# One of four state pairs read out on TensorE from turned states; VectorE makes a wide a in even tiles only

### What is the reference?

```python
def longhorn_scan(xc, dtv, k, q, dt_b, Dp):
    def step(S, inp):
        x_t, dt_t, k_t, q_t = inp
        d = jax.nn.sigmoid(dt_t + dt_b)
        k2 = k_t * k_t
        d = d / (1.0 + d * jnp.sum(k2, -1, keepdims=True))
        S = S * (1.0 - d[:, :, None] * k2[:, None, :]) + (d * x_t)[:, :, None] * k_t[:, None, :]
        y_t = jnp.einsum('bdn,bn->bd', S, q_t) + Dp * x_t
        return (S, y_t)
    ...
y = longhorn_scan(xc, dtv, k, q, dt_head_b, D_param)
y = y * jax.nn.silu(z)
h_red = y @ reduce_w.T
```

### Which lines change?

For pair 1 of every tile (`TURNED = 1`) GpSimd no longer multiplies the states by q. TensorE turns each of the two states, four blocks of 128 x 128, into the feeding bank; ScalarE copies the bank to `st_turned`; TensorE then multiplies each turned block by a diagonal matrix of q into the bank y, after the tile's other pairs. GpSimd makes these diagonals once a chunk. VectorE makes the wide a of pair 0 in even tiles only, and GpSimd makes it in odd tiles. The gated tile is written over zg instead of a buffer of its own, yg.

```diff
-    POOL_A = PAIRS_N - 1
+    TURNED = 1
...
-        yg = s.sb("yg", [D, CH])
+        q_diag, st_turned = (s.sb(x, [D, 2, NCH, D]) for x in ("q_diag", "st_turned"))
...
+        by_dve = lambda n: n % (2 * PAIRS_N) == 0
+        dve_as = lambda n: n // (2 * PAIRS_N) + 1
+        pool_as = lambda n: n + 1 - dve_as(n)
+        product = lambda n: n // PAIRS_N * (PAIRS_N - 1) + n % PAIRS_N - (n % PAIRS_N > TURNED)
...
+                def make_diagonals(c):
+                    pool.wait_ge(qq_loaded[TURNED], 32 * (c + 1))
+                    if c:
+                        pool.wait_ge(S["turned_added"], c * NT)
+                    for j in range(2):
+                        i_ = nc.gpsimd.tensor_tensor(q_diag[:, j], qq[:, 2 * TURNED + j, :].rearrange("p (x t) -> p x t", t=D),
+                                                     ident[:].unsqueeze(1).broadcast_to([D, NCH, D]), ALU.mult)
+                    i_.then_inc(S["q_diag_ready"], 1)
...
                 for n in range(N):
                     k, p = n // PAIRS_N, n % PAIRS_N
-                    if p != 2 and n + 2 < N:
+                    if n + 2 < N and not by_dve(n + 2):
                         make_a(n + 2)
-                    pool.wait_ge(S["st_ready"], 2 * n + 2)
...
+                    if p != TURNED:
+                        multiply(n)
+                    elif k % NT == 0:
+                        make_diagonals(k // NT)
...
+                def turn_state(k, j):
+                    n = k * PAIRS_N + TURNED
+                    pe.wait_ge(S["st_ready"], 2 * n + j + 1)
+                    pe.wait_ge(S["taken"], turn_at[k, j] - 1)
+                    for x in range(NCH):
+                        mm = nc.tensor.transpose(feed_ps[:, x * D:x * D + D], st[n % ST][:, j, x * D:x * D + D], ident[:])
+                    mm.then_inc(S["fed"], 1)
+
+                def add_turned(k):
+                    pe.wait_ge(S["q_diag_ready"], k // NT + 1)
+                    for j in range(2):
+                        pe.wait_ge(S["taken"], turn_at[k, j])
+                        for x in range(NCH):
+                            mm = nc.tensor.matmul(y_ps[:, k % 2, x * D:x * D + D], st_turned[:, j, x, :], q_diag[:, j, x, :],
+                                                  start=False, stop=(j == 1), skip_group_check=True)
+                    mm.then_inc(S["turned_added"], 1)
...
+                    if p == TURNED:
+                        turn_state(k, 0)
+                        return
+                    if p == TURNED + 1:
+                        turn_state(k, 1)
+                    pe.wait_ge(S["qs_ready"], product(n) + 1)
...
+                    if p == PAIRS_N - 1:
+                        add_turned(k)
...
+                def keep_turned(k, j):
+                    if k:
+                        act.wait_ge(S["turned_added"], k)
+                    act.wait_ge(S["fed"], turn_at[k, j])
+                    nc.scalar.activation(flat(st_turned[:, j]), feed_ps[:], ACT.Copy).then_inc(S["taken"], 1)
...
+                    if p > TURNED:
+                        keep_turned(k, p - TURNED - 1)
...
                     if n >= ST:
-                        dve.wait_ge(S["qs_ready"], n - ST + 1)
+                        if (n - ST) % PAIRS_N == TURNED:
+                            dve.wait_ge(S["fed"], turn_at[(n - ST) // PAIRS_N, 1])
+                        else:
+                            dve.wait_ge(S["qs_ready"], product(n - ST) + 1)
...
                 def gate_tile(k):
-                    dve.wait_ge(S["y_ready"], PAIRS_N * (k + 1))
+                    dve.wait_ge(S["y_ready"], (PAIRS_N - 1) * (k + 1))
+                    dve.wait_ge(S["turned_added"], k + 1)
                     dve.wait_ge(S["taken"], z_at[k])
-                    if k:
-                        dve.wait_ge(S["red_ready"], k)
-                    V.tensor_tensor(yg[:], y_ps[:, k % 2, :], zg[k % 2][:], ALU.mult).then_inc(S["yg_ready"], 1)
+                    V.tensor_tensor(zg[k % 2][:], y_ps[:, k % 2, :], zg[k % 2][:], ALU.mult).then_inc(S["yg_ready"], 1)
...
                     if p == PAIRS_N - 1 and k + 1 < TILES:
-                        make_a(n + 1)
+                        if by_dve(n + 1):
+                            make_a(n + 1)
                         make_dx(k + 1)
```

More of the change, by code:

```diff
@@ L2371, in longhorn_scan @@
             "zero_carry fed taken dt_ready sig_ready gate_ready dx_ready dve_a_ready pool_a_ready "
-            "a1_ready b_ready st_ready carry_ready qs_ready y_ready yg_ready red_ready red_stored").split()}
+            "a1_ready b_ready st_ready carry_ready qs_ready q_diag_ready y_ready turned_added yg_ready red_ready red_stored").split()}
         flat = lambda ap: ap.rearrange("p a b -> p (a b)")
@@ L2382, in refills @@
             return out
-        row_at, z_at, feeds = {}, {}, 0
+        by_dve = lambda n: n % (2 * PAIRS_N) == 0
+        dve_as = lambda n: n // (2 * PAIRS_N) + 1
+        pool_as = lambda n: n + 1 - dve_as(n)
+        product = lambda n: n // PAIRS_N * (PAIRS_N - 1) + n % PAIRS_N - (n % PAIRS_N > TURNED)
+        row_at, z_at, turn_at, feeds = {}, {}, {}, 0
         for p in range(PAIRS_N):
@@ L2395, in longhorn_scan @@
                 z_at[n // PAIRS_N] = feeds
+            if n % PAIRS_N > TURNED:
+                feeds += 1
+                turn_at[n // PAIRS_N, n % PAIRS_N - TURNED - 1] = feeds
         with nc.Block() as block:
@@ L2409, in _ @@
                         fetch_keys(sp, broadcast, c, p)
-                        sp.wait_ge(S["qs_ready"], n + 1)
+                        if p == TURNED:
+                            sp.wait_ge(S["q_diag_ready"], c)
+                        else:
+                            sp.wait_ge(S["qs_ready"], product(n) + 1)
                         fetch_queries(sp, broadcast, c, p)
@@ L2426, in make_a, with multiply @@
                                             ALU.mult).then_inc(S["pool_a_ready"], 1)
+                def make_diagonals(c):
[6 more added lines that the diff above has]
+                    i_.then_inc(S["q_diag_ready"], 1)
+                def multiply(n):
+                    k, p, m = n // PAIRS_N, n % PAIRS_N, product(n)
+                    pool.wait_ge(S["st_ready"], 2 * n + 2)
+                    if k % NT == 0:
+                        pool.wait_ge(qq_loaded[p], 32 * (k // NT + 1))
+                    if m >= QS:
+                        pool.wait_ge(S["y_ready"], m - QS + 1)
+                    nc.gpsimd.tensor_tensor(qs[m % QS][:], st[n % ST][:], qq[:, 2 * p:2 * p + 2, :],
+                                            ALU.mult).then_inc(S["qs_ready"], 1)
                 make_a(1)
@@ L2454, in project_dt @@
                     if k:
-                        pe.wait_ge(S["dve_a_ready"], k)
+                        pe.wait_ge(S["dve_a_ready"], dve_as(PAIRS_N * (k - 1)))
                         pe.wait_ge(S["dx_ready"], k)
@@ L2464, in reduce_tile @@
                         pe.wait_ge(S["red_stored"], c)
-                    nc.tensor.matmul(red_ps[:], w_red[:, i, :], yg[:], start=(i == 0),
+                    nc.tensor.matmul(red_ps[:], w_red[:, i, :], zg[k % 2][:], start=(i == 0),
                                      stop=(i == NT - 1)).then_inc(S["red_ready"], 1)
+                def turn_state(k, j):
[13 more added lines that the diff above has]
+                    mm.then_inc(S["turned_added"], 1)
                 def read_out(n):
@@ L2473, in read_out @@
                             pe.wait_ge(S["yg_ready"], k - 1)
-                        nc.tensor.matmul(y_ps[:, k % 2, :], d_diag[:, i, :], xc[:, i, c * CH:c * CH + CH], start=True, stop=False)
-                    pe.wait_ge(S["qs_ready"], n + 1)
+                        nc.tensor.matmul(y_ps[:, k % 2, :], d_diag[:, i, :], xc[:, i, c * CH:c * CH + CH], start=True, stop=False,
+                                         skip_group_check=True)
+                    if p == TURNED:
+                        turn_state(k, 0)
[3 more added lines that the diff above has]
+                    pe.wait_ge(S["qs_ready"], product(n) + 1)
                     for j in range(2):
-                        mm = nc.tensor.matmul(y_ps[:, k % 2, :], ident[:], qs[n % QS][:, j, :], start=False,
-                                              stop=(p == PAIRS_N - 1 and j == 1))
+                        mm = nc.tensor.matmul(y_ps[:, k % 2, :], ident[:], qs[product(n) % QS][:, j, :], start=False,
+                                              stop=False, skip_group_check=True)
                     mm.then_inc(S["y_ready"], 1)
@@ L2507, in wait_a @@
                 def wait_a(n):
-                    k, p = n // PAIRS_N, n % PAIRS_N
-                    if p:
-                        act.wait_ge(S["pool_a_ready"], k * POOL_A + p)
+                    if by_dve(n):
+                        act.wait_ge(S["dve_a_ready"], dve_as(n))
                     else:
-                        act.wait_ge(S["dve_a_ready"], k + 1)
```

(5 more changed lines are left out.)

### What does the profiler show before the change?

The page is one execution under the profiler, slowest core; times in us unless marked ns, Lnnn a source line. Parts: engine busy times, 40 slices in busy tenths (PEclk is TensorE's granted clock), DMA queues, the critical chain, the costliest instruction groups (busy, mean ns, idle before and its releaser), DMA issues. The chain is left out here.

```text
span 1564.7 us, 30596 instructions
## 1 busy us (share of the span) xinstructions
PE 1137.5 (73%) x6868; PEld 702.9 (45%) x6868; DVE 1312.1 (84%) x6998; ACT 675.4 (43%) x1834; POOL 893.6 (57%) x1520
## 2 busy tenths in 40 slices
PE   4679985777777777788777777777777777455553
PEld 2134332222222222236677666676677665233221
DVE  5645566999999999955888888888888886999996
ACT  3532285555455464414333333333333334454531
POOL 1000020999999999943556565665656563354555
PEclk9879997899999999998555555555555556566655
DMA  3035322205014040046000000000000000000000
GB/s 99 8 97 178 95 67 71 50 0 108 0 28 80 1 98 11 0 107 90 3 7 0 7 0 7 0 7 0 7 7 0 7 0 8 2 5 6 6 6 8
DMA packets 89289, 50.01 MB, mean 32 GB/s; under 512 B 58686, under 2 KB 74544, under 8 KB 89008
## 3 DMA queue, kind: packets, MB, share of 16 engines
q1 hardware_dynamic: 89224, 49.35, 14.3%
HBM read 44.61 MB, written 4.46 MB: 31 GB/s over the span
## 5 line engine op out<-in xcount | busy, mean ns | idle before, releaser
L2477 PE MATMUL ls_y_ps<-ls_qs,top_ident 128*128 128x512 f32 x384 | 209.0, 676 | 84.0 <-POOL ls_qs L2438 83.1
L2619 DVE TENSOR_TENSOR_SCAN ls_st<-ls_a,ls_carry,ls_b_ps 128x512 f32<-128x512 f32 x192 | 234.3, 1261 | 8.6 <-ACT ls_a L2533 8.6
L2438 POOL TENSOR_TENSOR ls_qs<-ls_st,l1s_qq 128x1024 f32<-128x1024 f32 x96 | 225.2, 2357 | 12.7 <-DVE ls_st L2619 12.1
L1967 ACT ACTIVATE tc_wb<-tc_state_ps 128x34 f32<-128x34 f32 x257 | 51.1, 199 | 323.7 <-PE tc_state_ps L1955 323.0
L2425 POOL TENSOR_TENSOR ls_a<-ls_sig,ls_nk 128x1024 f32<-128x1024 f32 x72 | 169.7, 2357 | 8.0 <-ACT ls_nk L2518 8.0
L2533 ACT ACTIVATE ls_a<-ls_a 128x1024 f32<-128x1024 f32 x96 | 100.9, 1056 | 156.6 <-POOL ls_a L2425 107.4
L2477 PEld LDWEIGHTS ls_y_ps<-ls_qs,top_ident 128*128 128x128 f32 x384 | 74.5, 208 | 207.4 <-POOL ls_qs L2438 144.8
L1955 PE MATMUL tc_state_ps<-l1t_grad,l1t_up 128*64 128x17 f32 x1024 | 164.2, 268 | 0.0
L1955 PEld LDWEIGHTS tc_state_ps<-l1t_grad,l1t_up 128*64 128x64 f32 x1024 | 153.6, 227 | 0.0
L1943 PE MATMUL tc_p_ps<-tc_wb,l1t_ab 128*64 128x17 f32 x512 | 93.2, 263 | 76.5 <-DVE tc_wb L2043 73.0
L1803 POOL COPY l1t_raw<-l1t_kT 128x32 f32 (+1 forms) x65 | 13.6, 210 | 216.7 <-PE tc_state_ps L1955 216.7
(11 more groups left out here) (435 smaller groups left out, 3375.7 us busy)
## 6 DMA issues: line engine op xcount, KB each, us to landing
moe_share<-comb_scratch SPq DMA_DIRECT2D x64, 128.0 KB, 2.9
l1s_kk<-k_scratch SPq DMA_DIRECT2D x32, 256.0 KB, 7.8
l1s_qq<-q_scratch SPq DMA_DIRECT2D x32, 256.0 KB, 8.3
l_moe_w<-in_moe_w SPq DMA_DIRECT2D x34, 192.0 KB, 2.6
turned_scratch<-l1t_token SPq DMA_DIRECT2D x8, 256.0 KB, 3.6
l1t_rows<-turned_scratch SPq DMA_DIRECT2D x8, 256.0 KB, 5.4
emb_ids_i<-in_ids SPq DMA_DIRECT2D x1, 1024.0 KB, 4.9
l1t_raw<-in_cos SPq DMA_DIRECT2D x4, 256.0 KB, 3.4
```

The source lines that it names most:

```text
L2438: nc.gpsimd.tensor_tensor(qs[n % QS][:], st[n % ST][:], qq[:, 2 * p:2 * p + 2, :], ALU.mult).then_inc(S["qs_ready"], 1)
L2477: mm = nc.tensor.matmul(y_ps[:, k % 2, :], ident[:], qs[n % QS][:, j, :], start=False, stop=(p == PAIRS_N - 1 and j == 1))
L2619: V.tensor_tensor_scan(st[n % ST][:, j, :], a_[p][:, j, :], b_ps[:, j, :], carry[:, k % NT, 2 * p + j:2 * p + j + 1], ALU.mult, ALU.add).t ...
```

### How fast was the old version?

| what | value |
|---|---|
| time, median of 3 runs | 1566.79 us (1562.33 to 1567.98) |
| profiled execution, own time | 1566.63 us |
| its span | 1564.7 us |
| busy over the span: VectorE | 1312.1 us (84%) |
| busy over the span: TensorE | 1137.5 us (73%) |
| busy over the span: GpSimd | 893.6 us (57%) |
| busy over the span: ScalarE | 675.4 us (43%) |
| first and last scan instruction start | 271.8 and 672.1 us |

### What happened to the run time?

Change in run time: +0.35%.

The changed kernel takes 1568.57 us (median of 13 runs, 1566.85 to 1573.31), the kernel before 1564.91 us beside it (13 runs, 1560.17 to 1568.04). By these medians it is 3.7 us slower. The ratio, worked out over all of the runs, is 1.0035, with a 95% interval of 1.0023 to 1.0047: 0.35% slower, where 0.9% faster was forecast. The profiled execution took 1567.23 us, its span is 1565.3 us.

A forecast was written before the change was run, and what follows sets the result against it. The prediction took VectorE's own work to bound the scan: 1566.8 us less 14.6 us of removed a, with about a microsecond given back in waits at the feeding bank, makes 1553 us, 1546 to 1576 in 8 cases of 10.

The forecast's parts named there:

- VectorE's own work sets the end: Scan, 271 to 675 us: VectorE, busy 393.4 of 404 us, idles nearly only for ScalarE's a + 1, so it bounds.
- the 14.6 us of removed a: VectorE in the scan: 12 of its 24 wide a, at 1213 ns each, are removed, saving 14.6 us.
- about a microsecond: Scan: time given back in waits where the feeding bank passes between TensorE and ScalarE, about a microsecond.
- ScalarE's copies from the bank: ScalarE in the scan: 48 added copies at 592 ns, 28 us, come after the a + 1 VectorE needs next.
- TensorE's work by tile: TensorE in each scan tile: small and 10 large products make 15 to 16 us of about 16.2 us, close.
- The small passes: TensorE, each tile: 16 added 128-column products, hardly below their loads, take about 6 to 7.5 us.
- GpSimd would not take over: GpSimd in the scan: 28.3 us less, 9.4 us of diagonals more, ending at about 370 us, below VectorE's 378.8.
- TensorE's small passes as the bound: Rival: small products with loads, partly at low clock, make tiles 17.6 us, not 16.8; 1586 us; slower by over 0.5%: 0.17.

### Why the gain did not come

**The main cause.** Turning one pair of states on TensorE brought VectorE new waits that were larger than the work the change took from it. From the first dx to the last gated tile VectorE was busy for 11.3 us less (394.5 to 383.3 us) and idle for 16.7 us more (13.9 to 30.6 us). With the turned pair alone and all of VectorE's a kept, the kernel took 1577.06 us, 12.4 us more than the kernel before, with VectorE idle for 24.5 us; shifting a to GpSimd as well gained most of that back, to 1568.57 us, 0.35% slower than before. Two edits took the waits away: no turning in the last tile of each chunk, and the turned states added behind the next tile's dt and z products. With both, the turned pair left VectorE idle for 14.4 us, nearly as before, and cost 3.2 us instead of 12.4 us; the whole change took 1561.92 us, no different from the kernel before (ratio 0.9991, 0.9976 to 1.0006). So new waits of VectorE are the cause. Neither edit showed it by itself: the first gave 1567.88 us and the second 1572.63 us, since each let other waits grow.

**That VectorE's own work sets the end** was right for the kernel before: after the start and between the ends of chunks it shows no wait above 0.3 us, and a tile takes 16.48 us from its first scan to the next tile's. It was wrong to carry it over. The prediction took the 14.6 us of removed a and gave back "about a microsecond" for the feeding bank, the one bank through which TensorE hands rows of k2, z and now the turned states to ScalarE. This is the step that failed: instead of one microsecond, 16.7 us of idle time came. In the changed kernel VectorE waits 9.0 us for turned states, 8.6 us for the gate (the sigmoid of dt) and 6.3 us, not 5.0 us, for the last gated tile; 3.5 us of waits for a + 1 went. The other term was too large as well: the removed a were worth 11.3 us and not 14.6 us.

**The feeding bank.** The prediction took it that ScalarE's copies from the bank come behind the a + 1 that VectorE needs next, and in plain tiles they do. It did not ask what happens where eight rows of k2 use the same bank. There each user costs a turn of TensorE and ScalarE one after the other, the second turned state comes behind two rows, and the scan waits 2.9, 2.7 and 3.4 us at three chunk ends. Part of this took the place of 5.0 us of waits for a + 1 that were there before (8.6 us less the 3.6 us at the start), so its net cost is smaller than 9.0 us. How much smaller no run shows: with pair 1 of the last tile of each chunk back on GpSimd the 9.0 us were gone, but the waits for a + 1 rose by 8.8 us, as GpSimd had four products more.

**The order on TensorE.** The prediction summed TensorE's work by tile, 15 to 16 us, and asked if it fits. It fits: TensorE was busy for 310.1 of the 404 us from 271 to 675 us. The small passes were over-sized. The prediction held that they can hardly go below the 0.19 us of their weight loads, and they took 0.12 us each: 8 products in 16 passes took 1.95 us and the two turned states 0.63 us each, 3.2 us together and not 6 to 7.5 us. What mattered was the place of 1.95 us in the queue, ahead of dt. The gate and z come behind it, then a silu, a 1.28 us table load and two sigmoids. Moved behind dt and z, it left no wait for the gate at all (8.6 us before the move). The time still rose to 1572.63 us in that run: the diagonals of the next chunk then waited 6.3 us for their buffer, the gated tile 4.0 us in the scan, and the scans 13.5 us for a + 1 (5.1 us with the change).

**The size of the gain.** A removed a saves less than its 1.21 us. VectorE's timeline of the changed kernel, from the gated tile to the next scan, in a tile with the a and in one without:

```profile
519.88 0.67 DVE L2689 TENSOR_TENSOR ls_zg<-ls_y_ps,ls_zg 128x512 f32<-128x512 f32 x1
520.47 1.28 DVE L2669 TENSOR_TENSOR ls_b_ps<-ls_dx_ps,l1s_kk 128x512 f32<-128x512 f32 x2
521.86 0.70 DVE L2651 TENSOR_TENSOR ls_dx_ps<-ls_gate_ps,l1s_xc 128x512 f32<-128x512 f32 x1
522.46 2.44 DVE L2681 TENSOR_TENSOR_SCAN ls_st<-ls_a,ls_carry,ls_b_ps 128x512 f32<-128x512 f32 x2
...
535.44 0.67 DVE L2689 TENSOR_TENSOR ls_zg<-ls_y_ps,ls_zg 128x512 f32<-128x512 f32 x1
536.02 1.28 DVE L2669 TENSOR_TENSOR ls_b_ps<-ls_dx_ps,l1s_kk 128x512 f32<-128x512 f32 x2
537.22 1.21 DVE L2659 TENSOR_TENSOR ls_a<-ls_gate_ps,ls_nk 128x1024 f32<-128x1024 f32 x1
...
538.94 2.44 DVE L2681 TENSOR_TENSOR_SCAN ls_st<-ls_a,ls_carry,ls_b_ps 128x512 f32<-128x512 f32 x2
```

With the a the scan starts 538.94 - 535.44 = 3.50 us after the gated tile, without it 522.46 - 519.88 = 2.58 us. That is 0.92 us for each of 12, about 11 us and not 14.6 us: an instruction on VectorE starts before the one ahead has ended, and dx behind the b starts a bit later (1.39 us after the first b) than a did (1.20 us). In this case's profiles, VectorE's busy time over the scan falls by 11.3 to 12.0 us with the 12 a. In the kernels with both edits the shifted a gained 409.4 - 406.2 = 3.2 us of the stretch (3.8 us of the time, 1565.74 to 1561.92 us), still not 11 us.

**That GpSimd would not take over** was right as a sum (369.3 us busy against 378.9 us) and too simple as a schedule. The even tiles, in which VectorE makes no a for the next one and needs 15.55 us (first scan to first scan), are those in which GpSimd has four a and three products, 7 x 2.31 = 16.2 us by the distance of their starts. In plain tiles this did no harm, since the even ones show no wait of VectorE; the odd ones give the time back. At the start of a chunk the diagonals add 2.5 us. With both edits, the kernel with the shifted a has 7.6 us more waits than the one without (27.4 against 19.8 us): 5.7 us for a + 1, 5.3 of them in the first two tiles of the three later chunks, and 1.9 us for gated tiles. That sum is what keeps the rest of the 11 us. That the diagonals are behind the late a + 1 is argued from a timeline; no run isolates it.

**TensorE's small passes as the bound**, the rival with 1586 us, was wrong in its mechanism: it had every tile at 17.6 us, while plain tiles took VectorE's 15.55 and 16.48 us, or up to 0.9 us more where the gate was late, and TensorE's granted clock went up by 0.01 to 0.04 in each stretch.

### What carries over to other kernels?

When work moves to an engine with spare time, ask what stands behind it in that engine's queue before asking if it fits: here 1.95 us a tile, ahead of the next tile's first product, cost 8.6 us of waits over the scan although the engine was a quarter idle. A buffer that two engines hand back and forth is a serial resource; count its users at the busiest moment, not on average. A reordering that takes one wait away can lengthen the life of another buffer, so look for the wait to reappear there before judging the idea by the time. And the size of a wait in a profile is not what its removal saves: here 9.0 us went and 8.8 us came, and only two edits together showed in the time. Last, compare busy times over the same work and not over fixed moments: fixed ones gave 14.5 us here, by chance just what was forecast, and the same work gave 11.3 us.

### What did the runs show of the hardware?

- Back-to-back float32 passes of 128 columns do not cost their listed weight loads: 16 passes took 1.95 us, 0.12 us each, though each load is listed with a median of 0.192 us. 16 such loads would be 3.07 us one after the other, so as the profile lists them they overlap each other as well as the passes.
- A float32 turn of 128 x 128 shows one pass, 0.273 us long by itself and 0.63 us for four; a product of that size shows two. The Trainium skill, in "TensorE: Matmul & The Clock Gate", section "Part 4: PE-mode transpose", has about 275 ns for such a turn of bf16 in one kernel. The float32 turn here is listed with nearly the same; no turn of bf16 was run.
- The weight load of a bf16 row (120x128) took 0.099 us and that of a float32 one of the same shape 0.191 us; the float32 blocks of the turns took 0.148 us. The same page of the Trainium skill, section "Weight-path perf modes — Fast Weight Load (FWL) and DoubleRow", says that the fast load is on for 128 weights of types other than float32, and puts it at about twice as fast. The first two numbers agree with that; no run here changes the type alone.
